# A sequence block on one core: the last block's gate and projection by channels, the decays as sixteen products

**Profiler page.** One profiled execution on the slowest core, in us unless ns is written; L12 is line 12 of the kernel. 1 busy time (PEld: TensorE's weight loads), 2 busy tenths in 40 slices (PEclk: granted clock), 3 DMA queues, 4 the chain that ended last, 5 costly groups with the idle time before them and its releaser, 6 DMA issues.

```text
span 1732.9 us, 82779 instructions
## 1 busy us (share of the span) xinstructions
PE 1613.8 (93%) x36130; PEld 1344.2 (78%) x36130; DVE 1401.3 (81%) x2632; ACT 1332.3 (77%) x2398; POOL 1242.5 (72%) x1226
## 2 busy tenths in 40 slices
PE   3797999999999999999999999999999999999984
PEld 2676888878788887878888787888878788887762
DVE  4677788788888878888887888888788888878776
ACT  5867788787887878788787878888787878877760
POOL 2455586877868687786868778786877777687751
PEclk8899999999999999999999999999999999999995
DMA  7000212113031211303131120313113031211211
GB/s 174 21 22 21 81 25 73 41 29 89 22 90 31 84 31 32 87 21 90 31 88 27 39 80 22 88 31 87 27 31 88 22 90 30 74 27 46 62 53 41
DMA packets 174122, 93.07 MB, mean 54 GB/s; under 512 B 78530, under 2 KB 169538, under 8 KB 173762
## 3 DMA queue, kind: packets, MB, share of 16 engines
q1 hardware_dynamic: 172498, 87.41, 18.4%
q10 hardware_dynamic: 1264, 0.38, 0.1%
HBM read 51.56 MB, written 36.18 MB: 51 GB/s over the span
## 4 chain that ended last, share of the span: by engine, by line
PE 66%; DVE 11%; POOL 10%; ACT 8%; issue 4%; DMA 1%; SPq 0%; ACTq 0%; POOLq 0%; DVEq 0%
PE ps L1485 33%; PE ps L1539 7%; PE ps L1468 6%; PE ps L1514 4%; PE ps L1525 4%; PE ps L1556 4%; POOL CC L892 3%; POOL BB L892 3%; PE ps L1609 3%; POOL XW L908 3%; DVE TAP L560 3%; PE ps L1628 2%; PE ps L1561 2%; ACT TAP L1178 2%; DVE CC L557 1%
## 5 line engine op out<-in xcount | busy, mean ns | idle before, releaser
L1485 PE MATMUL ps<-UT,WALL 128*128 128x260 f16 (+1 forms) x6912 | 865.2, 275 | 38.2 <-DVE TAP L560 36.3
L1485 PEld LDWEIGHTS ps<-UT,WALL 128*128 128x128 f16 x6912 | 649.9, 98 | 156.9 <-DVE TAP L560 43.9
L892 POOL TENSOR_TENSOR BB<-BB,TAP 128x512 f32<-128x512 f32 x256 | 332.6, 1299 | 247.2 <-DVE TAP L560 239.7
L892 POOL TENSOR_TENSOR CC<-CC,TAP 128x512 f32<-128x512 f32 x256 | 326.8, 1277 | 110.5 <-DVE TAP L560 104.5
L560 DVE SCALAR_TENSOR_TENSOR TAP<-ps,PAR,TAP 128x512 f32<-128x512 f32 x544 | 403.5, 742 | 0.0
L1170 ACT ACTIVATE BB<-ps,PAR 128x512 f32<-128x512 f32 x256 | 199.0, 777 | 233.2 <-PE ps L1485 232.0
L1178 ACT ACTIVATE TAP<-ps,PAR 128x512 f32<-128x512 f32 x544 | 372.9, 685 | 0.0
L557 DVE SCALAR_TENSOR_TENSOR CC<-ps,PAR,CC 128x512 f32<-128x512 f32 x256 | 191.9, 750 | 143.3 <-ACT TAP L1178 140.1
L557 DVE SCALAR_TENSOR_TENSOR BB<-ps,PAR,BB 128x512 f32<-128x512 f32 x256 | 191.1, 747 | 92.4 <-ACT TAP L1178 87.8
L1170 ACT ACTIVATE CC<-ps,PAR 128x512 f32<-128x512 f32 x256 | 200.8, 784 | 47.8 <-PE ps L1485 46.4
L1539 PEld LDWEIGHTS ps<-CC,BB 64*64 64x64 f32 x8192 | 145.7, 134 | 67.0 <-issue 57.2
(11 more groups left out here) (168 smaller groups left out, 2160.6 us busy)
## 6 DMA issues: line engine op xcount, KB each, us to landing
yo_d<-YSB SPq DMA_DIRECT2D x256, 64.0 KB
LNU<-in_L_attn_u SPq DMA_DIRECT2D x16, 512.0 KB, 4.8
yd_d<-YSB SPq DMA_DIRECT2D x256, 32.0 KB
EU<-ecs_d SPq DMA_DIRECT2D x32, 256.0 KB
YDO<-yo_d SPq DMA_DIRECT2D x128, 64.0 KB
EU<-in_L_attn_u SPq DMA_DIRECT2D x16, 512.0 KB, 4.5
out<-XRB SPq DMA_DIRECT2D x32, 256.0 KB, 2.2
YDO<-yd_d SPq DMA_DIRECT2D x30, 256.0 KB
```

Source lines behind the costliest of these rows:

```text
L892: g_.tensor_tensor(dst, dst, TAP[tile][:, :], ALU.add).then_inc(f_pool.sem, 1)
L1485: i = mm(dst, w[:, k, wp, :], utp[:, k, up, cols], start=n == 0, stop=n == KT * len(PARTS) - 1, skip_group_check=quadrant)
```

**Old kernel.**

| | before |
|---|---|
| profiled execution, its own time | 1734.76 us |
| its span | 1732.9 us |
| TensorE busy, 850 to 950 us | 97.63 us of 100 |
| VectorE, ScalarE, GpSimd busy, 850 to 950 us | 84.19, 80.59, 77.50 us of 100 |
| granted clock, 850 to 950 us | 1.00 |
| chain that ended last, share of TensorE | 66% |
| of it the decays' products (L1525) | 4% |
| TensorE busy, 1690 to 1733 us | 17.64 us of 43 |
| granted clock, 1690 to 1733 us | 0.58 |
| the last block's gate on VectorE, eight steps of 0.69 us | 1700.11 to 1705.75 us |

**Task.**

```python
xBCzA = u @ W_in.T                                  # u: layer-normed input
xBC   = conv4(xBCzA[..., :CONV_DIM]) + conv_b       # x, B, C
Lmat  = exp(segsum(Ac))                             # decays inside a chunk, per head
Y_diag = einsum('bclhn,bcshn,bhcls,bcshp->bclhp', Cc, Bc, Lmat, Xc)
Y_off  = einsum('bclhn,bchpn,bhcl->bclhp', Cc, prevs, exp(A_cum))
y = (Y_diag + Y_off) + D * x
x = x + (y * silu(z + z_bias)) @ W_out.T            # gate, output projection
x_q = mxfp4(layernorm(x)); w_q = mxfp4(weight)
x = x + einsum('bsd,od->bso', x_q, w_q) + bias      # FFN
```

**Change tried.** In `decays`, each product with 64 output rows becomes two with 32. In the last block, the gate runs first on the lower and then on the upper channels, with a semaphore for the loads of each; the projection adds the lower channels' product first and the upper channels' when they are gated, for each half of the tokens in a PSUM tile of its own; the FFN bias is a product of the identity with the bias rows that begins the linear layer's sum, and GpSimd's two additions of it go. In `root` two instructions of GpSimd change places.

```diff
+        def wot_bank(b, i):
+            return ps[i][:, :, 0:D] if b == NBLK - 1 else psG.rearrange("p (s d) -> p s d", s=2)
+        def ffn_bank(b, i):
+            return ps[0 if i else 2][:, :, 0:D] if b == NBLK - 1 else psG.rearrange("p (s d) -> p s d", s=2)
...
             def c_out(b, i):
-                dve.wait_ge(n_pool.sem, n_pool.after(f"bias{i}", b))
+                if b < NBLK - 1:
+                    dve.wait_ge(n_pool.sem, n_pool.after(f"bias{i}", b))
...
-            def e_gate(b, p, i):
+            def e_gate(b, p, ct, i):
                 cols = slice(i * HT, (i + 1) * HT)
-                dve.wait_ge(ld_y, y_loaded(b))
-                e_then(v_.tensor_tensor(YO[i], YO[i], ECS[:, :, cols], ALU.mult), f"yo{i}")
+                y = YO[i][:, ct, :]
+                dve.wait_ge(ld_e[ct], (6 if ct else 8) * 16)
+                e_then(v_.tensor_tensor(y, y, ECS[:, ct, cols], ALU.mult), f"yo{ct}{i}")
...
+            t = NBLK - 1
+            e_gate(t, 1, 0, 0)
+            e_gate(t, 1, 0, 1)
             c_out(NBLK - 2, 1)
-            t = NBLK - 1
-            e_gate(t, 1, 0)
-            e_gate(t, 1, 1)
+            e_gate(t, 1, 1, 0)
+            e_gate(t, 1, 1, 1)
...
             def root(i, ve, dst, shift, mean, var, steps, turn):
+                g_.tensor_scalar(ve, var, EPS, None, ALU.add).then_inc(steps.sem, 1)
                 g_.tensor_scalar(shift, mean, -1.0, None, ALU.mult)
-                g_.tensor_scalar(ve, var, EPS, None, ALU.add).then_inc(steps.sem, 1)
...
             for i in range(2):
                 c_root(NBLK - 1, i)
-            for i in range(2):
-                c_bias(NBLK - 1, i)
...
                 for sub in range(NSUB):
-                    for half in range(2):
-                        c8 = sub * 2 + half
-                        i = mm(out_t[half * Q:(half + 1) * Q, sub], RS[e][:, c8, :],
+                    for r in range(4):
+                        c8, rows = sub * 2 + r // 2, slice(r % 2 * 32, r % 2 * 32 + 32)
+                        i = mm(out_t[r * 32:(r + 1) * 32, sub], RS[e][:, c8, rows],
                                RM[e][:, c8, :].rearrange("r (h l) -> r h l", h=2), start=True, stop=True)
...
+            def e_project(i, ct):
+                pe.wait_ge(e_dve.sem, e_dve.after(f"gate{ct}{i}", 0))
+                for s in range(2):
+                    x = mm(wot_bank(NBLK - 1, i)[:, s, :], YO[i][:, ct, s * P:(s + 1) * P], WOT[:, ct, :],
+                           start=ct == 0, stop=ct == 1)
+                if ct:
+                    x.then_inc(c_pe.sem, 1)
+
+            def e_bias(i):
+                for s in range(2):
+                    mm(ffn_bank(NBLK - 1, i)[:, s, :], ident, FB[:, :], start=True, stop=False)
...
             c_transpose(last - 1, 1)
             c_linear(last - 1, 1)
+            pe.wait_ge(f_dve.sem, f_dve.after("b1", pair_turn(last, NP - 1, True)))
+            e_project(0, 0)
+            pe.wait_ge(f_dve.sem, f_dve.after("c1", pair_turn(last, NP - 1, True)))
+            e_project(1, 0)
+            pe.wait_ge(y_act.sem, y_act.after("ysb", NG - 1))
+            e_bias(0)
+            e_project(0, 1)
+            e_project(1, 1)
+            pe.wait_ge(e_dve.sem, e_dve.after("res0", 0))
+            e_bias(1)
             pe.wait_ge(c_dve.sem, c_dve.after("out1", last - 1))
-            c_project(last, 0)
-            pe.wait_ge(b_act.sem, b_act.after("lm", NG - 1))
-            c_project(last, 1)
-            pe.wait_ge(e_dve.sem, e_dve.after("res0", 0))
             c_transpose(last, 0)
             c_linear(last, 0)
```

More of the change, by code:

```diff
@@ L184, in build @@
         ld_u, ld_uc, ld_y = sem("ld_u"), sem("ld_uc"), sem("ld_y")
+        ld_e = [sem("ld_e0"), sem("ld_e1")]
         ld_rows = [sem("ld_rows0"), sem("ld_rows1")]
@@ L229, in build @@
         q_pool = Steps(sem("q_pool"), "xs0 clip0 xq0 xs1 clip1 xq1", lead=1)
-        e_dve = Steps(sem("e_dve"), "yo0 yd0 yx0 gate0 yo1 yd1 yx1 gate1 res0 stats0 aggr0 res1 stats1 aggr1 "
+        e_dve = Steps(sem("e_dve"), "yo00 yd00 yx00 gate00 yo01 yd01 yx01 gate01 "
[1 row of a table added]
                                     "amax0 expo0 step0 inv0 fac0 xs0 clip0 bits0 clamp0 up0 q0 xq0 "
@@ L247, in y_loaded @@
         def y_loaded(b):
-            return ((b + 1) * Y_DMAS + (2 if b == NBLK - 1 else 0)) * 16
+            return (b + 1) * Y_DMAS * 16
         def at(i):
@@ L396, in load_last @@
                         heads = ecs_d[b][k * (NH // 2):(k + 1) * (NH // 2)].unsqueeze(1)
-                        sync.dma_start(ECS[:, k, :], heads.broadcast_to([NH // 2, HD, T])).then_inc(ld_y, 16)
+                        sync.dma_start(ECS[:, k, :], heads.broadcast_to([NH // 2, HD, T])).then_inc(ld_e[0], 16)
                 for half in range(2):
@@ L402, in load_last @@
                         sync.dma_start(YO[half][:, ct, s * P:(s + 1) * P],
-                                       pairs[half * 2 + s, :, 0:16, :]).then_inc(ld_y, 16)
-                    sync.dma_start(YD[half][:, ct, :], yd_d[b][ct * P:(ct + 1) * P, cols]).then_inc(ld_y, 16)
+                                       pairs[half * 2 + s, :, 0:16, :]).then_inc(ld_e[ct], 16)
+                    sync.dma_start(YD[half][:, ct, :], yd_d[b][ct * P:(ct + 1) * P, cols]).then_inc(ld_e[ct], 16)
                 if ct == 0:
@@ L619, in c_res @@
                 dve.wait_ge(c_pe.sem, c_pe.after(f"wot{i}", b))
-                v_.tensor_tensor(XR[i], psE[bank(b, i)], UC[:, 2 * i:2 * i + 2, :].rearrange("p s d -> p (s d)"), ALU.add
+                v_.tensor_tensor(XR[i].rearrange("p (s d) -> p s d", s=2), wot_bank(b, i), UC[:, 2 * i:2 * i + 2, :], ALU.add
                                  ).then_inc(c_steps(b)[0].sem, 1)
@@ L674, in c_out @@
             def c_out(b, i):
-                dve.wait_ge(n_pool.sem, n_pool.after(f"bias{i}", b))
+                if b < NBLK - 1:
+                    dve.wait_ge(n_pool.sem, n_pool.after(f"bias{i}", b))
                 dve.wait_ge(c_pe.sem, c_pe.after(f"ffn{i}", b))
-                v_.tensor_tensor(XR[i], psE[bank(b, i)], XR[i], ALU.add).then_inc(c_steps(b)[0].sem, 1)
+                x = XR[i].rearrange("p (s d) -> p s d", s=2)
+                v_.tensor_tensor(x, ffn_bank(b, i), x, ALU.add).then_inc(c_steps(b)[0].sem, 1)
             def e_then(ins, name):
@@ L681, in e_then @@
                 dve.wait_ge(e_dve.sem, e_dve.after(name, 0))
-            def e_gate(b, p, i):
+            def e_gate(b, p, ct, i):
                 cols = slice(i * HT, (i + 1) * HT)
-                dve.wait_ge(ld_y, y_loaded(b))
-                e_then(v_.tensor_tensor(YO[i], YO[i], ECS[:, :, cols], ALU.mult), f"yo{i}")
-                e_then(v_.tensor_tensor(YO[i], YO[i], YD[i], ALU.add), f"yd{i}")
+                y = YO[i][:, ct, :]
+                dve.wait_ge(ld_e[ct], (6 if ct else 8) * 16)
+                e_then(v_.tensor_tensor(y, y, ECS[:, ct, cols], ALU.mult), f"yo{ct}{i}")
+                e_then(v_.tensor_tensor(y, y, YD[i][:, ct, :], ALU.add), f"yd{ct}{i}")
                 dve.wait_ge(h_pool.sem, h_pool.after("xs", b))
-                e_then(v_.tensor_tensor(YO[i], YO[i], XC[p][:, :, cols], ALU.add), f"yx{i}")
+                e_then(v_.tensor_tensor(y, y, XC[p][:, ct, cols], ALU.add), f"yx{ct}{i}")
                 dve.wait_ge(a_pool.sem, a_pool.after("gz", b))
-                v_.tensor_tensor(YO[i], YO[i], GZ[p][:, :, cols], ALU.mult).then_inc(e_dve.sem, 1)
+                v_.tensor_tensor(y, y, GZ[p][:, ct, cols], ALU.mult).then_inc(e_dve.sem, 1)
             def e_quantised(b, i):
@@ L1602, in c_project @@
             def c_project(b, i):
[L1603 to L1606, removed]
+                pe.wait_ge(c_pool.sem, c_pool.after(f"gate{i}", b))
                 for s in range(2):
                     for ct in range(2):
-                        x = mm(psE[bank(b, i)][:, s * D:(s + 1) * D], YO[i][:, ct, s * P:(s + 1) * P], WOT[:, ct, :],
+                        x = mm(psG[:, s * D:(s + 1) * D], YO[i][:, ct, s * P:(s + 1) * P], WOT[:, ct, :],
                                start=ct == 0, stop=ct == 1)
                 x.then_inc(c_pe.sem, 1)
+            def e_project(i, ct):
[8 more added lines that the diff above has]
+                    mm(ffn_bank(NBLK - 1, i)[:, s, :], ident, FB[:, :], start=True, stop=False)
             def c_transpose(b, i):
@@ L1624, in c_linear @@
                 for s in range(2):
-                    dst = psE[bank(b, i)][:, s * D:(s + 1) * D]
+                    dst = ffn_bank(b, i)[:, s, :]
                     for k in range(KT):
                         for part in range(3):
-                            x = mm(dst, XQT[:, s * KT + k, :], WQT[:, k, part, :], start=k == 0 and part == 0,
-                                   stop=k == KT - 1 and part == 2)
+                            x = mm(dst, XQT[:, s * KT + k, :], WQT[:, k, part, :],
+                                   start=b < NBLK - 1 and k == 0 and part == 0, stop=k == KT - 1 and part == 2)
```

(8 more changed lines are left out.)

**Estimate beforehand.** The prediction took TensorE's queue to bound the steady blocks, until VectorE's and GpSimd's hand-overs take over. The loop's 12 us and the tail's 5 us (3 and 2) make 17 us, so 1721 us, between 1705 and 1736.

**Effect.** The kernel now needs 1.4% less time.

After the change the kernel takes 1710.8 us, the median of 4 runs (1707.13 to 1715.17), against 1737.4 us before (4 runs): a ratio of 0.9855, 95% interval 0.9834 to 0.9876. The profiled execution took 1710.04 us, with a span of 1708.2 us, 24.7 us under the one before.

The account below looks back on a forecast made before the run.

Parts of the forecast that it names:

- TensorE's queue sets the loop's pace: Steady blocks: TensorE is busy 97.6% from 850 to 950 us, others 84% or less, so shortening its queue should largely reach the end.
- a wide product costs 43 ns and narrow ones 16: Decays: eight wide products hold the queue 0.34 us, sixteen narrow about 0.25; 0.09 us for each of 256 pairs, 23 us at most.
- half of the freed time reaches the end, 12 us: Loop: of at most 23 us freed in TensorE's queue, half, 12 us, counts, as a little idle time appears elsewhere.
- the tail gains 3 us from the gate and projection by channels: Last block: half of 5.7 us of gate and 6.60 us of projection before the normalisation is done earlier; 3 us taken.
- TensorE's earlier work would delay the second piece: Tail: TensorE's earlier half and the bias product follow the block before's linear layer, so may delay the second half a little.
- scaling and clip lose 2 us when GpSimd adds no bias beside them: Tail: first scaling and clip should take 0.69 and 0.43 us rather than 1.78 and 1.37, a gain of 2 us.
- The way to the slow side: Decays: at 43 ns whatever the width, sixteen take 0.69 us, 0.35 more a pair; kernel near 1820 us; slower given 0.07.

**Why the prediction was right about the range and wrong in its main reason.**

The forecast was 1721 us, a gain of 17 us; the kernel took 1710.8 us, a gain of 27, inside the range from 1705 to 1736.

**The main cause of the gain** is that the sixteen products with 32 output rows, made in place of eight with 64, take away two changes of tile width in each pair. The kernel before with this edit alone took 1714.6 us, 20.8 us less than the kernel before beside it; the whole change gained 26.6 us. The instructions that overlap short moments show the edges. Before the change, first around the entry to the wide products, then around the exit (a count is that of the instructions in the moment):

```profile
905.64 0.20 PE L1514 MATMUL ps<-XW,BTK 128*32 128x32 f32 x1
905.77 0.25 PE L1525 MATMUL ps<-RM,RS 73*64 73x128 bf16 x2
...
905.96 0.22 PE L1525 MATMUL ps<-RM,RS 73*64 73x128 bf16 x2
906.11 0.27 PE L1556 MATMUL ps<-CC,SCR 128*16 128x64 f32 x4
```

and the same places after it:

```profile
903.06 0.20 PE L1525 MATMUL ps<-XW,BTK 128*32 128x32 f32 x1
903.08 0.40 PE L1536 MATMUL ps<-RM,RS 73*32 73x128 bf16 x15
...
903.27 0.22 PE L1536 MATMUL ps<-RM,RS 73*32 73x128 bf16 x1
903.30 0.41 PE L1567 MATMUL ps<-CC,SCR 128*16 128x64 f32 x16
```

With 64 rows the first decays start 0.13 us after the last of the states, and the product behind them 0.15 us after their last; with 32 rows both distances are 0.03 us at most. Over the 176 pairs from 300 to 1560 us in which these lines follow each other directly, the medians are 0.126 and 0.149 us before, 0.012 and 0.033 us after. In between, the wide products were no slower: from the first to the last start it is 0.195 us for eight wide products, two by two, and 0.193 us for sixteen narrow ones, four by four (medians). This is a busy TensorE in the page, since by their modelled ends the earlier instructions have not ended, and so neither gap stands among the idle times. With one wide product put among fourteen narrow ones, distances of 0.155 and 0.173 us appeared on its two sides, the decays held the queue for 0.48 in place of 0.23 us, and the kernel took 1745.7 us, above the kernel before. The Trainium skill says on its page "TensorEngine Tiling (Array Packing)", under Key Properties, that changing the tiling mode, and not just the tile, drains the engine; the trace agrees, with 0.13 us on the way in and 0.15 us on the way out.

**That TensorE's queue sets the loop's pace, with the other engines at 84% or less: right.** With half of the decays left out of the changed kernel, 0.11 us less in each pair or 28 us over 256 pairs, it took 1683.7 us, 27 us less.

**That a wide product costs 43 ns and narrow ones 16 because four column groups run at once: this step failed.** The 43 ns were an average with the exit's gap in it. Inside their group two wide products, or four narrow ones, start every 0.06 us, so for the same output neither is faster: that four narrow ones run at a time was right, that wide ones are slower was not. What the narrow ones saved lay at the edges. So the term was mis-sized as well: 0.09 us a pair was forecast; the decays' line gave 0.12 (medians of 0.344 and 0.226 us), and the states ahead of them, which the forecast left out, 0.11 (0.388 and 0.274). Together it is 0.23 us, 59 us over 256 pairs, not 23, and the scores behind them gave 0.02 us more.

**That half of the freed time reaches the end, 12 us: the share was wrong, and the two errors partly cancelled.** The last copy of outputs came 18.2 us earlier, under a third of 59. That the loop's gain came out as near to the forecast as it did is luck: the freed time was 2.6 times the forecast one, and the share of it that arrived was 0.31 in place of 0.5. The rest went into new waits of TensorE: from 300 to 1560 us those on VectorE and GpSimd grew by 11.7 us, as forecast, and those for issue (waits for which the profile shows no cause) by 12.3 us, from 0.5 to 12.8, which were not forecast. The waits for issue grow with the number of instructions. With half of the decays and eight products a pair they were 4.1 us; with about the same columns cut into sixteen products they were 13.7 us, and that kernel took 22 us longer (13 us of it from 0.05 us more in the queue for each pair). The number alone does not set them: with fifteen products a pair, one of them wide, they were 5.4 us in a kernel of 1745.7 us. Over all eight kernels they go with the pace of TensorE's instructions, its matmuls for each us of the span: 0.5 and 1.3 us at 20.8 and 20.9 with eight wide products, 4.1 at 21.5 with half of the decays, 5.4 at 21.8 with one wide product, and 10.9 to 14.6 at 22.2 to 22.4 in the four kernels with sixteen narrow ones. What the engine lacks in such a wait no row shows.

The starts in the two traces account for what did not arrive. Over the same 200 pairs (300.62 to 1559.77 us before, 297.08 to 1544.15 us after) the states, decays and scores held the queue for 48 us less. The outputs' products held it for 16.4 us more (11.0 of the 12.8 us of waits for issue lie among them or right behind them), the projections for 13.7 us more and the other lines for about 6 us more, so that 12 us were left. The list of waits shows only 24 us of these 36, since it counts idle time from the modelled end of the product before.

**That the tail gains 3 us from the gate and projection by channels: about right in size, with help that was not forecast.** From the last load's landing to the first residual sum it took 6.90 us before and 3.44 after. Of the 5.7 us of gate and 6.60 us of projection that the forecast set in front of the norm, 2.6 us overlapped: the projection began at 1703.12, while the gate ran to 1705.75. Part of the gain is the clock. Before, TensorE stood idle for 5.31 us ahead of the projection, whose products of the first half then started 0.43 us apart at a granted clock of 0.50, the level of 1.2 GHz. After the change TensorE was busy without a break from 1679.62 with the lower channels, and from 1683.04 on the products started 0.21 us apart at 1.00, the level of 2.4 GHz. At 0.43 us the four instructions of the first half's bias and the four behind them would have run some 1.7 us longer, to 1686.5, where the first residual sum now begins at 1685.38: by this estimate over 1 us of the 3.5 is the clock's. That TensorE's earlier work would delay the second piece cost nothing: it began at 1683.90, right behind the bias product and 0.16 us after its gate, while VectorE was still gating the other half.

**That scaling and clip lose 2 us when GpSimd adds no bias beside them: right.** They went from 1.78 and 1.37 to 0.69 and 0.43 us, and the stretch from the first half's rounding to the second's from 7.83 to 5.79. Another 0.9 us came at the end, from the last transposes on: the last linear layer took 2.74 us before and 2.09 after. Its granted clock was 0.50 at its start before, the lower level; after the change the transposes ahead of it ran at 1.00, and the layer's stretch has a mean of 0.67. TensorE had done the first half's transposes and linear layer ahead of both, so why the clock differed is not shown. The traces do not tie it to the tail's edits: with these alone the layer took 2.74 us, with the decays' edit alone 1.89. With the tail's edits alone the kernel took 1727.5 us, 7.9 us under before.

**The way to the slow side,** that each product holds the queue for 43 ns whatever its width, did not come: sixteen narrow ones held it for 0.23 us, 14 ns each, and the kernel became faster.

**What to carry to other kernels.**

Where small products of different tile widths follow each other on TensorE, read the starts of single instructions at the edges: a busy share of 97% hid a gap of over 0.1 us at each change of width, and making the widths alike freed 0.23 us a pair though the products themselves streamed no faster. Count each narrow product as an instruction too, since about the same columns in eight products a pair in place of sixteen took 22 us less here. What is freed in the queue that sets the pace does not all come back, so take the share that reaches the end from an experiment that frees a known amount.

**What was not expected of the hardware.**

TensorE's products for different output rows did not start in the order of the program: with four decays in a row to the same 32 rows, a product of the next line started at 904.06 us and decays that precede it at 904.07 and 904.11. The Trainium skill says in "TensorE: Matmul & The Clock Gate", Part 3, The mechanism, that matmuls start and end in the program's order; this trace does not agree for the starts, and the measured order decides here.

VectorE's gate slowed where GpSimd worked beside it. After the change, on the lower channels, the first half's two additions in SBUF took 1.15 and 1.37 us while GpSimd's rounding product and bias addition for the block before ran from 1674.39 to 1677.07, and the second half's took 0.42 us each after that. The product ahead of the two took 0.42 us at 1674.34, though GpSimd had begun, so which steps slow is not shown. It cost nothing, as VectorE then waited for the last load until 1681.94.
